# First modulation summed over chunks on ScalarE and VectorE, with spread biases, in a transformer block

## The diff under test

The first modulation is summed over the five chunks of conditions by ScalarE (first chunk) and VectorE (the other four) in an array, which ones then reduce over the partitions in one column product per chunk. The three biases come as one array of 14 rows, are split on GpSimd in 14 partitions and sent by DMA to their rows. Copies of key tiles run in the order of the destination. The second x is sent after the last chunk of modulation weights has landed, the first four later modulation loads move from ScalarE's queue to GpSimd's, and the first qkv product waits for each modulated chunk by itself.

```diff
         BIAS_ROWS = slice(REM, REM + 2)
-        bias_f = w1h_f[BIAS_ROWS, 0:FT * P + 2 * D]
         ada_room = w1h_f[:, VECTORS * D:10 * D].rearrange("p (s n) -> p s n", s=2)
         gates = stage_gates[:, 2 * JOB:].rearrange("p (k d) -> p k d", k=2)
+        BIASES = P + BIAS_ROW
+        bias_f = gates[0:FT, 0, 0:BIASES]
+        bias_h, bias_l = (gates[0:FT, 1, at:at + BIASES // 2].bitcast(F16) for at in (0, BIASES // 2))
...
             natural = REM if f == 2 * FULL else 0
-            by_block = dst[natural:m].rearrange("p (b e) -> p e b", e=E), src[natural:m].rearrange("p (e b) -> p e b", e=E)
-            keys = [by_block + (top[natural:m].rearrange("p (b e) -> p e b", e=E),)]
+            blocks = [a[natural:m].rearrange("p (b e) -> p b e", e=E) for a in (dst, top)]
+            keys = [(blocks[0], src[natural:m].rearrange("p (e b) -> p b e", e=E), blocks[1])]
             return [(dst[0:natural], src[0:natural], top[0:natural])] * (natural > 0) + keys
...
             sp.dma_start(tok[:, 0:TQ, :], x_blocks[0][:, 0:TQ, :]).then_inc(x_in[0], 16)
-            for at, b in ((0, qkv_b), (FT * P, proj_b), (FT * P + D, fc2_b)):
-                n = b.shape[0]
-                sp.dma_start(bias_f[:, at:at + n], b.rearrange("(a n) -> a n", a=1).broadcast_to([2, n])).then_inc(bias_loaded, 16)
+            sp.dma_start(bias_f, biases).then_inc(bias_loaded, 16)
             sp.dma_start(f_bias[:, :], fc1_b).then_inc(f_in, 16)
-            sp.wait_ge(ada_acc, KC)
+            sp.wait_ge(bias_split, 3)
+            sp.wait_ge(consts_set, ROWS_CLEAR)
+            for part, row in ((bias_h, REM), (bias_l, REM + 1)):
+                sp.dma_start(wq_l[row:row + 1, :, KF, :], part[:, 0:P]).then_inc(bias_in, 16)
+                sp.dma_start(wp_l[row:row + 1, KF, :], part[0:6, P:BIASES]).then_inc(bias_in, 16)
+                sp.dma_start(bias_rows[row:row + 1, :], part[6:12, P:BIASES]).then_inc(bias_in, 16)
+            sp.wait_ge(ada_in[KF], 32)
             sp.dma_start(tok[:, TQ:2 * TQ, :], x_blocks[0][:, TQ:2 * TQ, :]).then_inc(x_in[1], 16)
...
             constant(pool.memset(wq_l[REM:P, :, KF, :], 0.0))
+            constant(pool.memset(wp_l[REM:P, KF, :], 0.0))
+            constant(pool.memset(bias_rows[:, :], 0.0))
             constant(pool.memset(xb[REM:P, :], 0.0))
             constant(pool.memset(xb[BIAS_ROWS, :], 1.0))
-            constant(pool.memset(wp_l[REM:P, KF, :], 0.0))
-            constant(pool.memset(bias_rows[:, :], 0.0))
-            deviations(0)
-            pool.wait_ge(bias_loaded, 48)
+            pool.wait_ge(bias_loaded, 16)
             pool.tensor_scalar(bias_f, bias_f, WSCALE, None, ALU.mult).then_inc(bias_split, 1)
             pool.wait_ge(bias_split, 1)
-            pool.tensor_scalar(bias_top, bias_f, ident[BIAS_ROWS, REM + 1:REM + 2], None, ALU.mult).then_inc(bias_split, 1)
+            pool.tensor_copy(bias_h, bias_f).then_inc(bias_split, 1)
             pool.wait_ge(bias_split, 2)
-            pool.tensor_tensor(wq_l[BIAS_ROWS, :, KF, :], bias_f[:, 0:FT * P].rearrange("p (f n) -> p f n", f=FT),
-                               bias_top[:, 0:FT * P].rearrange("p (f n) -> p f n", f=FT), ALU.subtract).then_inc(bias_split, 1)
+            pool.tensor_tensor(bias_l, bias_f, bias_h, ALU.subtract).then_inc(bias_split, 1)
             pool.wait_ge(bias_split, 3)
-            pool.tensor_tensor(wp_l[BIAS_ROWS, KF, :], bias_f[:, FT * P:FT * P + D], bias_top[:, FT * P:FT * P + D], ALU.subtract).then_inc(bias_split, 1)
-            pool.wait_ge(bias_split, 4)
-            pool.tensor_tensor(bias_rows[BIAS_ROWS, :], bias_f[:, FT * P + D:], bias_top[:, FT * P + D:], ALU.subtract).then_inc(bias_split, 1)
-            pool.wait_ge(bias_split, 5)
+            deviations(0)
             constant(pool.tensor_copy(ident_h[:, :], ident[:, :]))
...
                     deviations(a)
-                if step == "B" and a == PAIRS - 2:
-
-                    pool.wait_ge(wq_high, PAIRS - 1)
+                if step == "B" and a in (2, PAIRS - 2):
+
+                    pool.wait_ge(wq_high, a + 1)
                     pool.wait_ge(ada_acc, KC)
-                    for j in range(4, ADA_JOBS - 1):
+                    for j in range(4) if a == 2 else range(4, EARLY):
                         for rows, src in jobs[j][0]:
...
         def _(act):
-            for c in range(KC):
-                if c == 3:
-                    act.dma_start(wq_stage[:, 0:2], qkv_w[:, 0:2]).then_inc(wq_in[0], 16)
-                if c < KF:
-                    act.dma_start(ada_stage[:, c, :], ada_w[c * P:(c + 1) * P, 0:MSA]).then_inc(ada_in[c], 16)
+            for c in range(KF):
+                act.dma_start(ada_stage[:, c, :], ada_w[c * P:(c + 1) * P, 0:MSA]).then_inc(ada_in[c], 16)
             act.dma_start(ada_stage[0:REM, KF, :], ada_w[KF * P:D, 0:MSA]).then_inc(ada_in[KF], 16)
             act.dma_start(ada_stage[REM:REM + 1, KF, :], ada_b[0:MSA].rearrange("(a n) -> a n", a=1)).then_inc(ada_in[KF], 16)
+            act.dma_start(wq_stage[:, 0:2], qkv_w[:, 0:2]).then_inc(wq_in[0], 16)
             act.wait_ge(cond_in, 16)
             act.activation(silu_c[0:REM, KF:KC], cond_c[0:REM, KF:KC], ACT.Silu).then_inc(silu_done, 1)
+            act.wait_ge(silu_done, 1)
+            act.wait_ge(ada_in[0], 16)
+            act.activation(ada_sum[:, 0:MSA], ada_stage[:, 0, :], ACT.Copy, scale=silu_c[:, 0:1]).then_inc(ada_acc, 1)
             for g in range(1, PAIRS):
                 act.dma_start(wq_stage[:, 2 * g:2 * g + 2], qkv_w[:, 2 * g:2 * g + 2]).then_inc(wq_in[g], 16)
-            for j in range(4):
-                for rows, src in jobs[j][0]:
-                    act.dma_start(job_room(j, rows, src), src).then_inc(stage_in[stage_signal(j)], 16)
...
                     room = job_room(a, r, jobs[a][0][0][1])
-                    if a == 0:
-
-                        act.wait_ge(bias_split, 5)
                     act.wait_ge(stage_in[stage_signal(a)], stage_filled(a))
...
+            def add_chunk(c):
+
+                r = slice(0, P if c < KF else REM + 1)
+                dve.wait_ge(ada_in[c], 16 if c < KF else 32)
+                dve.wait_ge(ada_acc, c)
+                dve.scalar_tensor_tensor(out=ada_sum[r, 0:MSA], in0=ada_stage[r, c, :], scalar=silu_c[r, c:c + 1], in1=ada_sum[r, 0:MSA],
+                                         op0=ALU.mult, op1=ALU.add).then_inc(ada_acc, 1)
+
+            dve.wait_ge(silu_done, 1)
+            add_chunk(1)
+            add_chunk(2)
+            dve.wait_ge(x_in[0], 16)
+            for t in range(TQ):
+                statistics(t)
+            means(0)
+            add_chunk(3)
+            normalize(0, tok[:, 0:TQ, :], ln1_norm)
+            add_chunk(4)
             low_weights(0)
-            dve.wait_ge(ada_acc, KC)
-            for v in range(2):
-                for r, to, of in ((slice(0, P), slice(0, KF), 0), (slice(REM, P), slice(KF, KC), KF), (slice(0, REM), slice(KF, KC), KC)):
-                    dst, src = mods[r, SHIFT_MSA + v, to], ps[r, BANK_V, v * COLUMN + of:v * COLUMN + of + to.stop - to.start]
-                    last = dve.tensor_scalar(dst, src, 1.0, None, ALU.add) if v else dve.tensor_copy(dst, src)
-                last.then_inc(mods_set, 1)
+            dve.wait_ge(mods_mm, 1)
+            take_columns(SHIFT_MSA, ps[:, BANK_V])
             dve.wait_ge(mods_set, 2)
...
-            def first_columns(c):
-
-                r = slice(0, P if c < KF else REM + 1)
-                pe.wait_ge(ada_in[c], 16 if c < KF else 32)
-                for v in range(2):
-                    for k in (*range(KF), KC, KF):
-                        at, width = ((k * P, P) if k < KF else (D - P, P) if k == KF else (KF * P, REM))
-                        last = pe.matmul(ps[0:width, BANK_V, v * COLUMN + k:v * COLUMN + k + 1], ada_stage[r, c, v * D + at:v * D + at + width],
-                                         silu_c[r, c:c + 1], start=False, stop=(c == KC - 1 and v == 1 and k == KF))
-                last.then_inc(ada_acc, 1)
-
             pe.wait_ge(consts_set, IDENTITY_SET)
-            pe.matmul(ps[:, BANK_V, 0:2 * COLUMN], ident[0:REM, :], ident[0:REM, REM:REM + 2 * COLUMN], start=True, stop=False)
-            pe.wait_ge(silu_done, 1)
-            first_columns(0)
-            first_columns(1)
             pe.wait_ge(ln1_norm, 1)
                 turn([tok[:, u] for u in range(TQ)], first_bank(0, k), k, ln1_mm, True)
-            for c in range(2, KC):
-                first_columns(c)
+            pe.wait_ge(ada_acc, KC)
+            columns(0, ps[:, BANK_V], mods_mm)
...
                     if n == 0:
-                        pe.wait_ge(bias_split, 3)
+                        pe.wait_ge(bias_in, 6 * 16)
                         pe.wait_ge(consts_set, XB_SET)
                         pe.wait_ge(wq_low, b // 2 + 1)
-                    if b == 0:
-                        pe.wait_ge(ln1_high, (a + 1) * KC)
                     bank = next_bank(step, a, b)
```

(34 more changed lines are left out.)

## What the kernel has to compute

```python
ada = jax.nn.silu(c) @ ada_w + ada_b
shift_msa, scale_msa, gate_msa, shift_mlp, scale_mlp, gate_mlp = jnp.split(ada, 6, axis=1)
x = x + gate_msa * _attention(_modulate(_layernorm(x), shift_msa, scale_msa), qkv_w, qkv_b, proj_w, proj_b)
x = x + gate_mlp * _mlp(_modulate(_layernorm(x), shift_mlp, scale_mlp), fc1_w, fc1_b, fc2_w, fc2_b)
# _modulate(x, shift, scale) = x * (1 + scale) + shift
```

## Where the time went without the edit

| | before |
|---|---|
| time, median of 3 | 522.01 us |
| the profiled execution: its time / its span | 521.09 us / 519.5 us |
| spans of the 8 cores | 510.3 to 519.5 us |
| busy, share of the span: TensorE, weight load, VectorE, ScalarE, GpSimd | 86%, 73%, 55%, 38%, 24% |
| chain that ended last: TensorE, VectorE, issue, ScalarE, DMA | 59%, 15%, 9%, 8%, 6% |
| modulation weights of 576 KB each (ScalarE's queue), issue to landing | 9.7 us median |
| first x, 576 KB: issued at / statistics on it start at | 1.50 us / 10.26 us |

### Profiler output for the unedited kernel

The page is one execution under the profiler, slowest core; times in us unless marked ns, Lnnn a source line. Parts: engine busy times, 40 slices in busy tenths (PEclk is TensorE's granted clock), DMA queues, the critical chain, the costliest instruction groups (busy, mean ns, idle before and its releaser), DMA issues.

```text
span 519.5 us, 11494 instructions; the slowest of 8 cores (510.3 to 519.5 us)
## 1 busy us (share of the span) xinstructions
PE 444.5 (86%) x3962; PEld 379.5 (73%) x3962; DVE 283.5 (55%) x587; ACT 199.0 (38%) x454; POOL 126.8 (24%) x91
## 2 busy tenths in 40 slices
PE   4696657567888688789779999999999999999996
PEld 4695545556677567687667878888888888888884
DVE  1927953687557567568977765354422543242223
ACT  1005732766557666778572423112211121111110
POOL 4990210350114899523560000000000000000000
PEclk9999996997879988999989999999999999999999
DMA  7972495251217967822411030001000100010001
GB/s 232 330 227 62 113 255 116 63 131 37 72 40 181 164 182 221 197 63 79 138 49 47 2 92 2 2 1 47 1 2 1 47 0 3 1 47 1 1 1 46
DMA packets 30344, 42.80 MB, mean 82 GB/s; under 512 B 3464, under 2 KB 22408, under 8 KB 30032
## 3 DMA queue, kind: packets, MB, share of 16 engines
q1 hardware_dynamic: 26062, 24.50, 19.2%
q10 hardware_dynamic: 2242, 9.61, 5.8%
q0 software_dynamic: 1984, 7.97, 5.5%
HBM read 30.00 MB, written 2.36 MB: 62 GB/s over the span
## 4 chain that ended last, share of the span: by engine, by line
PE 59%; DVE 15%; issue 9%; ACT 8%; DMA 6%; SPq 2%; DVEq 0%; POOL 0%; ACTq 0%; POOLq 0%
PE ps L1227 20%; PE ps L1255 20%; PE ps L1108 7%; DMA big<-qkv_out 3%; PE ps L1073 3%; ACT qkv_out L714 3%; DVE qkv_out L872 3%; PE ps L1196 3%; DVE tok L796 3%; SPq L461 2%; DVE stats L781 2%; DMA tok<-x_blocks 2%; PE ps L1030 2%; ACT probs L734 2%; PE ps L1159 1%
## 5 line engine op out<-in xcount | busy, mean ns | idle before, releaser
L1255 PE MATMUL ps<-big 128*128 128x288 f16 x864 | 117.0, 286 | 0.0
L1108 PE MATMUL ps<-xh,big 128*128 128x256 f16 (+1 forms) x504 | 78.7, 293 | 36.7 <-DVE qkv_out L872 30.5
L770 ACT ACTIVATE big<-ps,f_bias 128x256 f32<-128x256 f32 x72 | 34.0, 473 | 169.9 <-PE ps L1227 163.5
L1255 PEld LDWEIGHTS ps<-big 128*128 128x128 f16 x864 | 84.4, 98 | 19.5
L1108 PEld LDWEIGHTS ps<-xh,big 128*128 128x128 f16 (+1 forms) x504 | 50.5, 105 | 49.1 <-issue 41.0
L978 DVE CAST big<-big 128x256 f16<-128x256 f32 x72 | 21.1, 293 | 115.0 <-ACT big L770 115.0
L872 DVE SCALAR_TENSOR_TENSOR qkv_out<-ps,qkv_out 128x256 f16<-128x256 f32 (+1 forms) x60 | 42.9, 715 | 40.6 <-ACT qkv_out L714 40.3
L1227 PE MATMUL ps<-xh,w_h 128*128 128x256 f16 x360 | 62.8, 273 | 0.0
L1227 PE MATMUL ps<-xh,w_l 128*128 128x256 f16 x360 | 58.9, 273 | 0.0
L714 ACT ACTIVATE qkv_out<-ps 128x256 f16<-128x256 f32 (+1 forms) x60 | 42.0, 700 | 36.4 <-DMA big<-qkv_out 23.1
L1227 PE MATMUL ps<-xl,w_h 128*128 128x256 f16 x288 | 43.2, 273 | 0.0
(11 more groups left out here) (144 smaller groups left out, 733.2 us busy)
## 6 DMA issues: line engine op xcount, KB each, us to landing
big<-qkv_out SPq DMA_DIRECT2D x128, 64.0 KB
tok<-L_cond_fc_w POOLq DMA_DIRECT2D x9, 576.0 KB, 5.6
big<-L_cond_qkv_w ACTq DMA_DIRECT2D x7, 640.0 KB, 17.1
stage_gates<-L_cond_fc_w SPq DMA_DIRECT2D x6, 576.0 KB, 5.3
w_l<-L_cond_ada_w ACTq DMA_DIRECT2D x4, 576.0 KB, 9.7
w_l<-L_cond_ada_w POOLq DMA_DIRECT2D x4, 576.0 KB, 12.2
out<-tok SPq DMA_DIRECT2D x3, 576.0 KB, 2.8
tok<-x_blocks SPq DMA_DIRECT2D x2, 576.0 KB, 6.3
```

What stands on the lines that cost most here:

```text
L770: act.activation(gelu[:, m % 3, :], ps[:, fc1_bank(m), 0:QT], ACT.Gelu, bias=f_bias[:, m:m + 1], scale=1 / WSCALE).then_inc(gelu_done, 1)
L1108: last = pe.matmul(ps[0:m, bank, 0:QT], wa[:, 0:m], xa[:, quarter(a)], start=(i == 0), stop=(i == PASSES - 1))
L1255: last = pe.matmul(ps[:, 2 * u + k, 0:HALF], ga[:, m % 3, u * P:(u + 1) * P], wa[:, m, k * HALF:(k + 1) * HALF], start=(m == 0 and i == 0) ...
```

## A guess before measuring

It took a fixed order to bound the start until 44 us, then qkv copies and sends until the attention, and TensorE from about 280 us. 522 less 16 (start) less 6 (copies) gave 500 us, range 489 to 510.

## Measured

The edit saved 4.1% of the run time.

The changed kernel takes 501.65 us (median of 4 runs), against 521.84 us (median of 4 runs) of the kernel before on the same chip: a ratio of 0.9593, 95% interval 0.954 to 0.9645, so 3.6 to 4.6% faster.

The account below looks back on a forecast made before the run.

Parts of the forecast that it names:

- Both terms: The two savings taken from 522 us: 16 us for the earlier start, 6 us for the key tiles' copies.
- The copies' term: Key tiles' copies from PSUM, with strided reads instead of strided writes: 6 us on average, the strided read being unpriced.
- near half: Share of the 38 us of copy busy time on two engines that the chain of waits was said to hold.
- slower copies of 2 us: Strided PSUM reads taking 2 us a copy, part of the slower case of about 525 us, chance 0.03.
- The first product near 24 us, 20 us sooner: First qkv product at the kernel's start: near 24 us instead of 43.92 us, 16 us remaining after the give-back.
- some 7 us off the start: The two normalizations of x, 8.40 us beside GpSimd's bias scaling, lose some 7 us once the spread bias frees GpSimd.
- The second item: First modulation's column sum on TensorE: 15.2 us of products go, twelve on the summed array come, 2.5 us at 0.21 us each.
- The start on the first modulated chunk: First qkv product begins on the first modulated chunk instead of the fifth: another 1 to 2 us.
- That the spread bias is needed: Claim that spreading the biases frees GpSimd, so some 7 us of the normalization at the start go too.
- The forecast way to a slower time: Single-row bias transfers behind weight loads hold the first product to 35 us, with slow PSUM reads: about 525 us, chance 0.03.
- The give-back: First four later modulation loads, 2.3 MB, fall among the qkv sends, 10 us of full DMA: 5 us taken back.

## Looking back

### Why the prediction came true in its sum and missed in its terms

The prediction was 522 - 16 - 6 = 500 us, and 501.65 us were measured, with 3.6 to 4.6% less than before. Both terms were off, in opposite directions: the early start gives 7.2 us (without the new order of copies) to 8.7 us (with it) instead of 16, and the new order of the key tiles' copies gives 11.0 us (put into the kernel before) to 12.5 us (taken out of the changed one) instead of 6. That the sum came so near is luck.

**The main cause is the order of the key tiles' copies.** With that order alone, put into the kernel before, the time fell from 521.16 to 510.13 us; with it taken out of the changed kernel the time rose from 501.44 to 513.94 us. A key tile of 128 x 256 is permuted while it is copied from PSUM (float32) to SBUF (float16). With the permutation on the written side, one copy took 1.34 us on ScalarE; with it on the read side, in steps of 32 float32, all 60 copies take 387 ns on average on ScalarE and 418 ns on VectorE, no more than straight ones. The Trainium skill, "Advanced Engine Details and Errata", section "SBUF Cachelines", says that SBUF has lines of 16 bytes and that a line needs at least two hits to absorb the latency of an access. The old order wrote float16 values 16 bytes apart, one hit in each line, and this case's trace agrees with that rule (1.34 us against 0.39 us for a straight copy); no run tried another step, so that the line is the reason is not shown. The same page's "PSUM Cachelines" has 8-byte lines and says that non-contiguous patterns slow matmuls; here a strided read of PSUM by ScalarE and VectorE costs nothing that shows.

**The copies' term was mis-sized.** The prediction held that the chain of waits has near half of the copies' 38 us, then gave the term 6 us on average, since no row priced a strided read of PSUM; it forecast slower copies of 2 us as a way to lose. The reads turned out free. The busy time fell by 36.6 us on the two engines, and 11 to 12.5 us, a third of it, reached the end: TensorE's waits for the low copy fell from 22.3 to 8.3 us in the attention. By "near half" it would have been 19 us, so that share was too high and the discount for the unpriced read far too deep.

**The first product near 24 us, 20 us sooner, was too early.** It starts at 29.2 us in the median of the cores, 14.8 us sooner. The step that failed is the normalization: the prediction took some 7 us off the start because the two passes would run undisturbed by GpSimd. They did (1.18 us instead of 8.40 us), but VectorE waited until 12.68 us for the second chunk of weights and added two chunks to the sum before it turned to x, so that the statistics began at 15.75 us instead of 10.26 us and the transposes at 21.35 us instead of 22.04 us. Of the 7 us, 0.7 us arrived in the slowest core. The second item was mis-sized: the column sum is 24 matrix instructions in the trace and 4.9 us, not twelve and 2.5 us, as a one-column float32 product leaves two. From the start of the transposes to the last one-column product the gain is 10.2 us (7.5 instead of 17.7 us), where 12.7 us were forecast. The start on the first modulated chunk did more than its 1 to 2 us: the first product comes 1.2 us after the last one-column product, 4.1 us before. These three (0.7, 10.2 and 2.9 us) are the 13.8 us of the slowest core.

**That the spread bias is needed was right.** With the biases in two rows the normalizations took 8.40 us again beside GpSimd, against 1.18 us, and the first product waited for the bias rows until 43.87 us in the slowest core (41.9 us in the median); the kernel took 515.07 us, slower than the 510.13 us of the new copies alone. GpSimd's time goes more nearly with the elements in one partition than with their sum: 2944 in each of two rows took 7.97 us to scale, 224 in each of 14 rows 0.77 us. The Trainium skill, "SBUF — State Buffer", section "SBUF: two separate sides", states that among the engines' ports only the pair that GpSimd and VectorE share causes contention; the slowed normalizations agree. The forecast way to a slower time, by single-row bias transfers that come late, did not occur: the first product waited for ScalarE's modulation. What the spread gives without the sum, and what the wait for each chunk or the later load of the second x gives alone, no run shows.

**The give-back was right in its kind, too small, and its named cause is part of it at most.** The prediction took back 5 us of 20 because the first four of the nine later modulation loads would fall among the sends. Of the 14.8 us won at the first product, 4.2 us are lost before the first attention product, and 1 to 2 us more of the start's lead during the attention (with the copies the same in both, it is 7.8 us at the last qkv product). With these four loads moved ahead of the first sends, the stretch from the first qkv to the first attention product fell from 52.0 to 49.3 us in the median of the cores, in one execution each, but the time stayed at 501.86 us. With ten of the first quarter's sends issued by ScalarE instead of the sync engine it was 503.61 us, or 501.67 us with the four loads ahead as well; with all nine loads ahead 501.7 us. In each of these the waits changed place between sends under way and their issue, while the stretch stayed between 49 and 54 us (47.8 us before the change). What sets this stretch is not settled. The whole volume of loads and sends together may: that fits the windows of 42 to 72 us, in which the DMA is full, but no run took volume away. The issue on the sync engine's queue, at 0.6 to 0.8 us each, may: this is nearly all that the chain holds from 68.99 to 81.05 us with all nine loads ahead, and moving ten sends to ScalarE put them in front of ScalarE's own copies, so that this run doesn't rule it out.

### What to carry to other kernels

When a copy from PSUM to SBUF has to permute, write straight and read strided: 0.38 us against 1.34 us on ScalarE here, and about 0.42 against 1.3 us on VectorE. Work of few partitions and long rows on GpSimd is paid twice, by its own time and by VectorE's beside it, so spread it over partitions and let the DMA gather it. A pass that gets shorter gains only as much as what then holds up the next step allows: 7 us off the normalizations moved the transposes by 0.7 us, since VectorE had come to x later. A lead won at the start has to be followed mark by mark: here 14.8 us became 7 to 9 us at the end, while a change of two lines of the copy order was worth more.

### What the runs showed of the hardware that was not expected

Four weight loads of 576 KB, issued between 1.07 and 3.5 us on one queue, did not land evenly: the first was there when ScalarE used it at 7.35 us, the second only at 12.5 us (11.0 to 12.7 us over the cores), beside 576 KB of x. TensorE's granted clock fell to half (1.2 GHz of 2.4) after it had stood nearly idle: busy 0.53 of 6 us at 66 to 72 us, then a clock of 0.50 at 72 to 78 us in the changed kernel; before, busy 1.72 us at 72 to 78 us, then 0.54.
